# Routed expert tiles: ScalarE writes the hidden layer twice from PSUM, VectorE only subtracts

## The edit

The rounding copy of the hidden layer leaves VectorE. ScalarE applies the relu with its bias twice to each quarter of the layer, first into the fp32 tile `hid` and then into the rounded tile `hid_hi`, both from PSUM; a semaphore step comes once per pair of quarters. ScalarE also waits for the down product of two tiles before, which reads the `hid_hi` buffer that is to be overwritten.

```diff
 def relu(i, e):
     if i >= 2:
         act.wait_ge(lo_done, 2 * (i - 1))
-    for hc in range(HC):
-        act.wait_ge(hid_full, HC * i + hc // 2 * 2 + 2)
-        nc.scalar.activation(hid[i % 2][:, hc], hb[i % 2 * 2 + hc // 2][:, hc % 2 * SLOTS:(hc % 2 + 1) * SLOTS], ACT.Relu,
-                             bias=b1[:, ds(e, 1), hc]).then_inc(relu_done, 1)
+        act.wait_ge(out_full, 2 * (i - 1))
+    for n in range(2):
+        act.wait_ge(hid_full, HC * i + 2 * n + 2)
+        for to in (hid, hid_hi):
+            for hc in (2 * n, 2 * n + 1):
+                last = nc.scalar.activation(to[i % 2][:, hc], hb[i % 2 * 2 + n][:, hc % 2 * SLOTS:(hc % 2 + 1) * SLOTS], ACT.Relu,
+                                            bias=b1[:, ds(e, 1), hc])
+        last.then_inc(relu_done, 1)
...
 def split_hidden(i):
     if i >= 2:
         dve.wait_ge(out_full, 2 * (i - 1))
     for n in range(2):
-        dve.wait_ge(relu_done, HC * i + 2 * n + 2)
-        at = slice(2 * n, 2 * n + 2)
-        nc.vector.tensor_copy(hid_hi[i % 2][:, at], hid[i % 2][:, at]).then_inc(hi_done, 1)
-    for n in range(2):
-        dve.wait_ge(hi_done, 2 * i + n + 1)
+        dve.wait_ge(relu_done, 2 * i + n + 1)
         at = slice(2 * n, 2 * n + 2)
         nc.vector.tensor_tensor(hid_lo[i % 2][:, at], hid[i % 2][:, at], hid_hi[i % 2][:, at].bitcast(F32),
                                 ALU.subtract).then_inc(lo_done, 1)
```

More of the change, by code:

```diff
@@ L1416, in stage_hidden_experts @@
         relu_done = sem("relu_done")
-        hi_done = sem("hid_hi_done")
         lo_done = sem("hid_lo_done")
@@ L1696, in up @@
                     if i >= 2:
-                        pe.wait_ge(relu_done, HC * (i - 1))
+                        pe.wait_ge(relu_done, 2 * (i - 1))
                     for hc in range(HC):
@@ L1729, in _ @@
                     else:
-                        pe.wait_ge(relu_done, HC * MT)
+                        pe.wait_ge(relu_done, 2 * MT)
                     for kc in range(KC):
```

## The computation

```python
for e in range(E):                       # 8 experts, the two best per token
    h = jax.nn.relu(x_flat @ W1[e] + b1[e])      # 256 -> 512
    out = out + cw[:, e:e + 1] * (h @ W2[e] + b2[e])   # 512 -> 256
```

## The kernel as it stood

| | |
|---|---|
| median of three runs | 1016.18 us |
| profiled execution: its time / its span | 1018.27 us / 1016.5 us |
| mean granted TensorE clock, share of full speed | 0.873 |
| TensorE matmuls busy | 773.2 us (76%) |
| VectorE busy | 571.3 us (56%) |
| ScalarE busy | 429.9 us (42%) |
| GpSimd busy | 310.0 us (30%) |
| relu on ScalarE (L1554, 128x256) | 100 of 471 ns, 41.9 us |
| rounding copy on VectorE (L1621, 128x512) | 50 of 468 ns, 21.8 us |
| subtraction on VectorE (L1625, 128x512) | 50 of 731 ns, 34.6 us |

### One profiled run, no edit

How to read it: one execution, slowest core, us unless ns; L and a number is a source line. 1 busy time by engine, 2 the same in 40 slices (tenths; PEclk the granted TensorE clock), 3 DMA queues, 4 the chain that set the end, 5 groups by cost and what they waited for, 6 DMA issues and landing times. The chain is left out here.

```text
span 1016.5 us, 15552 instructions
## 1 busy us (share of the span) xinstructions
PE 773.2 (76%) x5586; PEld 697.1 (69%) x5586; DVE 571.3 (56%) x1277; ACT 429.9 (42%) x795; POOL 310.0 (30%) x240
## 2 busy tenths in 40 slices
PE   0850899799699998746269999952148898699997
PEld 0640888798698898635169999951118797488774
DVE  2512555446635545441859999933365536477876
ACT  1462444443535324165046666611057362444430
POOL 2304111112111112132068888737654000300111
PEclk9975899899899999865579999985578999699999
DMA  5213111102010110077013232213210000200000
GB/s 143 78 54 88 23 27 43 23 2 46 23 24 24 46 23 1 2 218 244 0 53 95 84 89 89 78 52 84 80 52 1 1 1 2 83 16 16 20 22 19
DMA packets 46850, 52.55 MB, mean 52 GB/s; under 512 B 12122, under 2 KB 37184, under 8 KB 46648
## 3 DMA queue, kind: packets, MB, share of 16 engines
q1 hardware_dynamic: 38836, 39.40, 13.4%
q0 software_dynamic: 4960, 11.07, 4.1%
q10 hardware_dynamic: 2980, 1.10, 0.5%
HBM read 40.27 MB, written 11.13 MB: 51 GB/s over the span
## 5 line engine op out<-in xcount | busy, mean ns | idle before, releaser
L73 PE MATMUL front_pj<-front_x_hi,front_w_lo 128*128 128x330 f32 (+1 forms) x320 | 100.5, 314 | 12.4 <-DVE front_value L807 10.7
L74 PE MATMUL front_pj<-front_x_lo,front_w_hi 128*128 128x330 f32 (+1 forms) x320 | 96.9, 303 | 0.0
L75 PE MATMUL front_pj<-front_x_hi,front_w_hi 128*128 128x330 f32 (+1 forms) x320 | 96.8, 302 | 0.0
L1458 POOL DMA_INDIRECT ffn_arena<-y_dram,ffn_gate_source x50 | 67.6, 1352 | 42.9 <-DVE ffn_gate_source L1350 31.2
L73 PEld LDWEIGHTS front_pj<-front_x_hi,front_w_lo 128*128 128x128 f32 x320 | 63.7, 199 | 16.0 <-DVE front_value L807 12.6
L587 POOL TENSOR_TENSOR front_scratch<-front_query_t,h 128x1100 f32<-128x1100 f32 x16 | 40.4, 2528 | 108.8 <-PE front_att L1116 108.8
L1466 POOL TENSOR_TENSOR ffn_w_lo<-ffn_raw,ffn_w_hi 128x1024 fp32r<-128x1024 f32 x25 | 59.9, 2395 | 24.9 <-ACT ffn_w_hi L1540 13.2
L2260 DVE SCALAR_TENSOR_TENSOR ffn_acc<-ffn_ob,ffn_gate_cw,ffn_acc 128x256 f32<-128x256 f32 (+1 forms) x126 | 60.9, 483 | 10.8 <-PE ffn_ob L75 7.0
L74 PEld LDWEIGHTS front_pj<-front_x_lo,front_w_hi 128*128 128x128 f32 x320 | 63.5, 198 | 0.2
L579 POOL TENSOR_TENSOR front_value_dec<-front_value,front_scratch 110x512 f32<-110x512 f32 x16 | 17.0, 1060 | 151.8 <-PE front_ts L1100 124.3
L75 PEld LDWEIGHTS front_pj<-front_x_hi,front_w_hi 128*128 128x128 f32 x320 | 63.2, 198 | 0.0
(11 more groups left out here) (336 smaller groups left out, 2308.6 us busy)
## 6 DMA issues: line engine op xcount, KB each, us to landing
h<-decay_rows_dram SPq DMA_DIRECT2D x16, 550.0 KB, 4.9
ffn_raw<-in_L_ffn_W SPq DMA_DIRECT2D x16, 512.0 KB, 8.2
places_dram<-ffn_arena SPq DMA_DIRECT2D x25, 256.0 KB, 2.1
y_dram<-ffn_arena SPq DMA_DIRECT2D x4, 550.0 KB
ffn_raw<-in_L_ffn_expert_w SPq DMA_DIRECT2D x8, 256.0 KB, 5.0
out<-ffn_out SPq DMA_DIRECT2D x14, 128.0 KB
rows<-in_txt SPq DMA_DIRECT2D x4, 330.0 KB
front_value<-in_L_attn_Wq SPq DMA_DIRECT2D x4, 256.0 KB, 3.9
```

The source lines that it names most:

```text
L73: nc.tensor.matmul(out, w_lo, x_hi, start=first, stop=False)
L74: nc.tensor.matmul(out, w_hi, x_lo, start=False, stop=False)
L75: return nc.tensor.matmul(out, w_hi, x_hi, start=False, stop=last)
L1458: nc.gpsimd.indirect_dma_start(out=xg[i % NX][:, o], out_offset=None, in_=m.y_dram, in_offset=bass.IndirectOffsetOnAxis(ap=router.source[: ...
```

## Forecast, written ahead of the run

The prediction took TensorE to bound the routed tiles. It added 0.73 us at the start, 0.84 at the end and 0.3 in the loop, less about 0.2: 1.7 us, giving 1017.9 us, range 1016.6 to 1020.4.

## Timing with the edit

New time over old: 1.0032, so close to no change.

The changed kernel is slower: the ratio to the kernel before is 1.0032, with a 95% interval of 1.0021 to 1.0042, or about 3.3 us (0.0032 x 1016.18). The medians of 20 runs each are 1020.83 and 1016.8 us, 4.0 us apart; the text goes by the ratio.

What follows compares the result with a forecast made beforehand.

Steps and rivals of the forecast that it cites:

- TensorE sets the pace: Routed tiles, 560 to 570 us: TensorE busy all 10.00 us at granted clock 1.00, ScalarE 6.69 us, VectorE 9.19.
- VectorE's copy was not on the path: Routed tiles: the cast leaving VectorE does not set the time; only the later ScalarE can move the end.
- One more relu costs 0.36 us: ScalarE: four relus in a row take 1.56 us against 0.84 for two, so one more costs 0.36 us.
- the rounding starts 0.84 us later: ScalarE in a loop tile: the doubled relu pairs end at 566.12, so W2's rounding, before at 565.28, starts 0.84 us later.
- The slack in the loop: Routed tiles: GpSimd's low part of W2 just meets the down product's need; 0.3 us counted for the whole loop.
- The sum: Whole kernel: 0.73 + 0.84 + 0.3 = 1.9 us, less about 0.2, so 1.7 us added; predicted 1017.9 us.
- the margin of 0.02: Loop tile: W2's low part ready at 570.32 at the latest, the down product that needs it starting at 570.34.
- The strongest way to the other side: Loop slack overdrawn by 0.2 us per tile, half passed on, 25 x 0.1 us: 1020.4 us, slower; slower had chance 0.40.
- The waits at the two ends: First and last tile, no slack: TensorE's waits for W2's low part add 0.73 us at the start, 0.84 at the end.
- the 0.2 us that the sum took off: First tile: about 0.2 us of the added start delay falls into TensorE's half-clock stretch and is subtracted.
- within 0.2%: Whole kernel's time: the outcome "no clear change", given chance 0.55, against faster 0.05 and slower 0.40.

## Review

### Why the kernel became slower, and what the prediction had right

The main cause: ScalarE writes the hidden layer twice and only then rounds W2, which it does in program order. The four extra relus make that rounding 0.8 us later; GpSimd's low part of W2 follows it, and the down product waits for the low part. In the loop the tile takes on average 6.174 us in place of 6.087. The 24th down product starts, in the kernel before and then in the changed one, at

```profile
667.27 0.28 PE L73 MATMUL ffn_ob<-ffn_w_hi,ffn_hid_lo 128*128 128x256 f32 x1
```

```profile
670.33 0.39 PE L73 MATMUL ffn_ob<-ffn_w_hi,ffn_hid_lo 128*128 128x256 f32 x1 [0.18 <-POOL ffn_w_lo L1465]
```

From the first tile's down product to there it takes 143.42 us (526.91 to 670.33) in place of 141.20 (526.07 to 667.27), 2.2 us more. At the first and the last tile TensorE's waits grew from 2.06 to 2.78 us and from 2.25 to 2.66 us. With ScalarE's extra writes alone, VectorE's copy kept, the ratio was 1.0037; with the copy gone and the layer written once it was 0.9994; with W2 rounded ahead of the relus in all tiles, all else as changed, it was 0.9945.

**TensorE sets the pace and VectorE's copy was not on the path.** Right: with the copy gone and the layer written once, a tile still took 6.087 us.

**One more relu costs 0.36 us, and the rounding starts 0.84 us later.** Nearly exact: eight relus kept ScalarE from 570.60 to 573.47, 2.87 us, where one tile before went from 563.20 to 565.28, 2.08 us. That is 0.79 us more.

**The slack in the loop is just used up, 0.3 us for all tiles.** This is the term that was mis-sized: it measured 2.2 us. The sum had GpSimd's low part ready 0.02 us before the down product's first matmul, and took the matmul's start for the moment of need. When the low part is ready it had nearly right: 7.12 us behind the tile's first relu (563.20 to 570.32), measured 7.15 (570.60 to 577.75). The moment of need it had wrong: the program waits ahead of the product's first weight load, which in the kernel before started 0.11 us ahead of the matmul (570.23 for the matmul at 570.34). The Trainium skill ("TensorE: Matmul & The Clock Gate", "Step-by-step: what each phase is for") says that TensorE pulls weight loads ahead of matmuls in flight; this trace agrees, with those 0.11 us. Add 0.05 us from GpSimd's end to the load (577.75 to 577.80), and the margin of 0.02 is an overrun of 0.14 us (0.11 + 0.05 - 0.02). The loop lost 0.17 us per two tiles (2 x 0.087), most of it in every second tile. The wait itself hardly shows as idle time; it shows as a step of 0.22 us behind the first matmul of the product where 0.12 is usual.

**The strongest way to the other side: overdrawn by 0.2 us per tile, of which half is passed on, 0.1 us per tile.** This is what happened, at 0.087 us per tile (6.174 - 6.087), with a stall of about twice that in every second tile.

**The waits at the two ends cost 0.73 and 0.84 us.** The first is right (2.78 - 2.06 = 0.72); the 0.2 us that the sum took off it for a half-clock stretch did not show, as the first down product took 4.63 us in both kernels, with 15 of its 24 matmuls at half clock (1.2 GHz). At the last tile the wait grew by 0.41 us only, since the down product ahead of it was itself late: its first matmul started 0.45 us behind the last of the up product (669.88 to 670.33), where 0.12 is usual.

**The sum.** 1017.9 us was the likeliest case; 1.0032 x 1016.18 is 1019.4 us, inside the range of 1016.6 to 1020.4, but slower by over 0.2%, which had a chance of 0.40 against 0.55 for "within 0.2%". The mechanism was right and the loop's term too small, by 1.9 us (2.2 - 0.3); with the 0.2 us that did not show, and 0.4 us too much at the last tile, that is about the 1.5 us between. What the traces give for the three places, 0.72 + 2.2 + 0.41 = 3.3 us, is also what was measured. That the two agree to a tenth is in part luck, as other stretches of the two traces differ by more than that.

**What stays open.** The stretch at half clock behind each long wait comes out differently in each trace. In the two traces compared the last down product had 15 of 24 matmuls at half clock before the change and none after it, so it took 4.62 us (672.49 to 677.11) and then 3.07 us (676.06 to 679.13). The granted clock (the figure before the last two: 0.50 is 1.2 GHz, 1.00 is 2.4) was 0.50 within that product before, and 1.00 all the way from 665 to 680 us after:

```profile
674.00:676.00 2.00, 2.00 (x11) 2.00 (x10) 0.00 (x0) 0.00 (x0) 0.00 (x0) 0.50 0.01 4
```

```profile
665.00:680.00 15.00, 11.29 (x92) 10.68 (x91) 5.65 (x12) 6.13 (x14) 4.74 (x2) 1.00 0.10 37
```

Behind the last down product, where the kernels are the same, the changed one's trace is 0.9 us longer (679.13 to the end of the span at 1019.43, 677.11 to 1016.55). So one trace of each can't divide the 3.3 us to better than a microsecond or so.

With W2 rounded first in tiles 1 to 23 of the changed kernel a tile took 6.078 us again, but the ratio stayed at 1.0029. In its trace 1.8 of the 2.5 us gained in the loop went back into a longer last wait and a last down product partly at half clock; that this explains the time of its other runs is argued, not shown. With W2 rounded first in the first and the last tile alone, changed kernel and kernel before stood 0.0021 apart in ratio, with overlapping intervals, and 3.2 us in their medians; but the changed kernel then waited 0.86 us in its second tile. How the 3.3 us divide between the loop and the two ends is therefore known from single traces only.

### What to carry to other kernels

Work that moves to an engine with idle time also delays what stands behind it on that engine's queue: follow the next instruction there to whoever waits for it, here from ScalarE's rounding over GpSimd to TensorE, before calling the move free. When a sum leaves a margin of some hundredths of a microsecond, count the producer-to-consumer step and the weight load ahead of the matmul too. Order can be worth more than the move: the rounding ahead of the relus in all tiles took the changed kernel from 1.0032 to 0.9945.

### What the runs showed of the hardware

VectorE's subtraction for W1's low part takes 1.21 to 1.23 us when GpSimd does not subtract at the same time, and about twice that, mostly 2.3 to 2.5 us, when it begins while GpSimd subtracts. In the changed kernel:

```profile
575.34 2.41 POOL L1465 TENSOR_TENSOR ffn_w_lo<-ffn_raw,ffn_w_hi 128x1024 fp32r<-128x1024 f32 x1 [0.64 <-issue]
...
576.29 2.54 DVE L1609 TENSOR_TENSOR ffn_w_lo<-ffn_raw,ffn_w_hi 128x1024 fp32r<-128x1024 f32 x1 [0.64 <-issue]
```

VectorE began 0.95 us into GpSimd's subtraction and ended at 578.83, 1.08 us after GpSimd's end at 577.75, nearly as if it had started only then. The same 1.08 us (once 1.09) stand behind GpSimd's end in 22 of the 25 tiles, in the kernel before as in the changed one. With W2 rounded first in tiles 1 to 23 GpSimd's subtraction moved away from it and it took 1210 ns on average. The Trainium skill ("SBUF — State Buffer", "Who interferes with whom") says that a tensor_tensor with both inputs in SBUF contends with GpSimd's reads, the pair of ports being an exclusive lock; these rows agree. It cost no time in the loop: the period was 6.078 us with 1212 ns (W2 rounded first in all tiles) and with 2352 ns (the kernel before with W2 rounded first in the first and the last tile alone).
